# A Perceiver kernel of six sub-layers: the key blocks of two row tiles and the attention's bias sum made on GpSimd instead of VectorE

**Profiler page.** One profiled execution on the slowest core, in us unless ns is written; L12 is line 12 of the kernel. 1 busy time (PEld: TensorE's weight loads), 2 busy tenths in 40 slices (PEclk: granted clock), 3 DMA queues, 4 the chain that ended last, 5 costly groups with the idle time before them and its releaser, 6 DMA issues.

```text
span 808.3 us, 19928 instructions
## 1 busy us (share of the span) xinstructions
PE 620.7 (77%) x7375; PEld 268.1 (33%) x7375; DVE 740.1 (92%) x1724; ACT 665.5 (82%) x774; POOL 455.5 (56%) x266
## 2 busy tenths in 40 slices
PE   1566868776778877788877888788778759999598
PEld 0221223453543332233333333233233324444243
DVE  6979999999884699999999999999999999999852
ACT  3898995433478999999899999999999977999711
POOL 3000006120329999999999999999999960000000
PEclk9985578786858999998999999999999999999879
DMA  6344453000413225050432505043150533650001
GB/s 222 122 156 154 148 172 124 2 2 2 209 58 163 114 104 211 7 216 26 195 132 86 215 5 216 30 190 158 60 215 3 216 131 141 238 215 2 27 1 52
DMA packets 20060, 95.80 MB, mean 119 GB/s; under 512 B 7573, under 2 KB 12705, under 8 KB 15882
## 3 DMA queue, kind: packets, MB, share of 16 engines
q1 hardware_dynamic: 19978, 94.59, 30.2%
HBM read 90.13 MB, written 2.88 MB: 115 GB/s over the span
## 4 chain that ended last, share of the span: by engine, by line
DVE 35%; PE 21%; ACT 18%; issue 13%; POOL 8%; DMA 2%; SPq 1%; DVEq 1%; ACTq 0%; POOLq 0%
PE psG L1434 11%; DVE idx L670 10%; ACT hot L1092 9%; POOL hot L565 8%; DVE val L665 8%; DVE left L667 6%; ACT junk L1142 5%; PE psG L1478 4%; DVE xnT L848 3%; PE psK L1206 2%; DVE gst L845 1%; DMA pts_dram<-hot 1%; SPq L348 1%; DVE st L615 1%; ACT spread L973 1%
## 5 line engine op out<-in xcount | busy, mean ns | idle before, releaser
L1434 PE MATMUL psG<-hot,fcur 128*32 128x512 bf16 x6144 | 380.4, 397 | 91.9 <-ACT hot L1092 57.3
L565 POOL TENSOR_SCALAR hot<-spread,stepb 128x2048 uint8<-128x2048 f16 x216 | 421.9, 1986 | 15.2 <-DMA fcur<-feat 15.2
L1092 ACT ACTIVATE hot<-spread,stepb 128x2048 uint8<-128x2048 f16 x200 | 388.4, 1994 | 1.1 <-POOL hot L556 1.1
L1434 PEld LDWEIGHTS psG<-hot,fcur 128*32 128x32 bf16 x6144 | 157.8, 100 | 314.9 <-ACT hot L1092 77.8
L670 DVE FIND_INDEX8 idx<-val,key 128x8 uint32<-128x512 f32 x256 | 170.5, 685 | 0.0
L665 DVE MAX8 val<-left 128x8 f32<-128x512 f32 x192 | 122.6, 680 | 0.0
L848 DVE TENSOR_REDUCE xnT<-psG 128x512 f32 (+1 forms) x128 | 86.7, 677 | 21.2 <-ACT junk L1142 21.1
L667 DVE MATCH_REPLACE8 left<-val,left 128x512 f32<-128x512 f32 x128 | 85.5, 675 | 0.0
L1206 PE MATMUL psK<-pts 4*128 4x512 f32 x128 | 71.3, 680 | 18.0 <-DMA pts<-pts_dram 17.9
L835 DVE TENSOR_SCALAR hot<-spread,pos 128x2048 bf16<-128x2048 f16 x96 | 66.2, 746 | 0.1
L526 POOL COPY spread<-wkv 128x512 f32<-128x512 f32 x1 | 0.6, 610 | 113.2 <-DMA hot<-in_L_attn_Wo 113.2
(11 more groups left out here) (256 smaller groups left out, 559.5 us busy)
## 6 DMA issues: line engine op xcount, KB each, us to landing
spread<-idx_dram SPq DMA_DIRECT2D x16, 4096.0 KB, 11.7
spread<-in_ctx SPq DMA_DIRECT2D x16, 1024.0 KB, 4.8
fcur<-feat SPq DMA_DIRECT2D x16, 96.0 KB, 13.0
x<-in_x SPq DMA_DIRECT2D x1, 1024.0 KB, 5.3
hot<-in_L_attn_Wo SPq DMA_DIRECT2D x1, 1024.0 KB
hot<-in_L_attn_mask SPq DMA_DIRECT2D x1, 1024.0 KB, 6.6
hot<-in_L_attn_weight SPq DMA_DIRECT2D x1, 1024.0 KB, 8.8
key<-max_dram SPq DMA_DIRECT2D x16, 64.0 KB, 2.0
```

Of the source, the lines that this page charges most:

```text
L565: pool.tensor_scalar(low_bytes(i % 2, m), spread[:, slot, RG * D * i:RG * D * (i + 1)], SAT, stepb[:, m:m + 1], ALU.mult, ALU.add).then_in ...
L1092: act.activation(low_bytes(i % 2, m), spread[:, slot, RG * D * i:RG * D * (i + 1)], ACT.Identity, bias=stepb[:, m:m + 1], scale=SAT).then_ ...
L1434: mm = pe.matmul(psG[F * j:F * j + F, i % 4, :], fcur[:, slot, part, m, :], hot[:, i % 2, m, D * j:D * j + D], start=(part == 0 and m == O ...
```

**Timings so far.**

- time, median of three runs: 810.86 us (809.19 to 812.43)
- the profiled execution: its own time, its span: 810.01 us, 808.3 us
- TensorE, MATMUL: 620.7 us busy, 77%
- VectorE: 740.1 us busy, 92%
- ScalarE: 665.5 us busy, 82%
- GpSimd: 455.5 us busy, 56%
- chain that ended last, by engine: VectorE 35%, TensorE 21%, ScalarE 18%, issue 13%, GpSimd 8%

**Reference program.**

```python
# x = x + sublayer(layernorm(x), ...), six times
x = x + L0_xattn(layernorm(x), ctx)        # quantised matmul
x = x + L0_attn(layernorm(x), ...)         # the change is here
x = x + L0_ffn(layernorm(x), ...)          # four low-rank experts, top 2
x = x + L1_xattn(ctx, layernorm(x), ...)   # 32 nearest neighbours, gather, norm, max
x = x + L1_attn(layernorm(x), ...)         # block-masked matmul
x = x + L1_ffn(layernorm(x), ...)

def L0_attn(x, Wq_d, bq_d, W_qk, b_qk, Wkv_d, bkv_d, Wv_u, bv_u, Wo, bo):
    C_q = x @ Wq_d + bq_d
    C_kv = x @ Wkv_d + bkv_d
    q = (C_q @ W_qk + b_qk).reshape(b, s, 32, 4)
    scores = einsum('bqhd,bkd->bhqk', q, C_kv) / sqrt(4)
    attn = softmax(scores, axis=-1)
    V = (C_kv @ Wv_u + bv_u).reshape(b, s, 32, 16)
    out = einsum('bhqk,bkhd->bqhd', attn, V).reshape(b, s, 512)
    return out @ Wo + bo
```

**Patch.** The key blocks of tiles 2 and 3 and the sum of `x` and `bvo` leave VectorE's queue. GpSimd makes them, after `ek` and ahead of its wait for `bkeep`. The bias sum, one instruction over all four tiles before, is four instructions of one tile each, and the semaphore `a_bias` counts them; the sum of attention and `x` of tile t waits for the tile's own. GpSimd waits for the tile's latents, for the key blocks before its own, and, ahead of the bias sums, for the first four readers of `x` in the second layer norm.

```diff
--- before.py
+++ after.py
@@ -544,6 +544,20 @@
             e.then_inc(ek_up, 1)
 
 
+            def keys(t):
+                pool.wait_ge(a_r_sb, t + 1)
+                pool.wait_ge(a_k_sb, t)
+                k = crep[:, P * t:P * t + P].rearrange("p (j k) -> p j k", j=JB)
+                pool.tensor_tensor(cblk[:, t], k.unsqueeze(2).broadcast_to([P, JB, HR, S]),
+                                   head8[:, :].unsqueeze(1).unsqueeze(3).broadcast_to([P, JB, HR, S]), ALU.mult).then_inc(a_k_sb, 1)
+
+            keys(2)
+            keys(3)
+            pool.wait_ge(pre_sb, 5)
+            pool.wait_ge(xn_up[1], NT)
+            for t in range(NT):
+                pool.tensor_tensor(x[:, t, :], x[:, t, :], bvo[:, :], ALU.add).then_inc(a_bias, 1)
+
             pool.wait_ge(bkeep_up, 1)
             pool.wait_ge(ld["bw"], 16)
             for t in range(NT):
@@ -720,7 +734,7 @@
 
             def add_attention(t):
                 dve.wait_ge(a_w_ps, t + 1)
-                dve.wait_ge(a_bias, 1)
+                dve.wait_ge(a_bias, t + 1)
                 dve.tensor_tensor(x[:, t, :], psM[:, :], x[:, t, :], ALU.add).then_inc(x_up[2], 1)
 
             first_search(0, 0, 2)
@@ -732,11 +746,7 @@
             dve.wait_ge(a_b_ps, 1)
             dve.tensor_tensor(ckb.rearrange("p b (f d) -> p b f d", f=HG), psI[:, 0:B * HG * DKV].rearrange("p (b f d) -> p b f d", b=B, f=HG),
                               head4[:, :].unsqueeze(1).unsqueeze(3).broadcast_to([P, B, HG, DKV]), ALU.mult).then_inc(a_b_sb, 1)
-            dve.wait_ge(pre_sb, 5)
-            dve.tensor_tensor(x[:, :, :], x[:, :, :], bvo[:, :].unsqueeze(1).broadcast_to([P, NT, D]), ALU.add).then_inc(a_bias, 1)
             softmax_top(1)
-            keys(2)
-            keys(3)
 
             dve.wait_ge(bsum_ps, 1)
             dve.tensor_scalar(bkeep[:, :, :], psM[:, 0:NT * 16].rearrange("p (t a) -> p t a", t=NT), 0.0, None, ALU.is_gt).then_inc(bkeep_up, 1)
```

**Forecast.** The prediction took VectorE's queue to bound the attention: 4.47 us removed less 0.60 us given back leaves about 3.87 us, so 810.86 - 3.87 = 806.99, with handshakes 807.1 us, range 804.8 to 810.3.

**Effect.** The edit saved 0.51% of the run time.

The kernel after took 806.72 us (median of twelve runs, 805.43 to 809.78), the kernel before, in runs on the same chips, 811.06 us (808.48 to 812.66). The ratio is 0.9949 with a 95% interval of 0.9935 to 0.9962, so the change is worth 3.1 to 5.3 us; half a per cent lies inside that interval.

What follows compares the result with a forecast made beforehand.

Steps and rivals of the forecast that it cites:

- VectorE's queue bounds the attention, and 4.47 us leave it: Attention, 160 to 200 us: waits run almost wholly through VectorE; bias sum (2.20 us) and two key blocks (2.27 us) go.
- The rival, that TensorE gains from having tile 2's block early: TensorE's scores for tile 2: the whole gain comes from no longer standing 3.94 us ahead of them; no chance given.
- Part comes back as a wait for tile 1's scores: Tile 1's maxima could start at 170.26, but TensorE's scores end at 170.86: 0.60 us given back, about 3.87 us left.
- handshakes: Added semaphore handshakes: a little on top of 806.99 us, making 807.1 us.
- GpSimd delivers in time: GpSimd, idle 32.77 us before 177.34: blocks ready near 167.2 and 170.4, bias near 174.5, so nothing is late.
- The bias term: Four bias sums on GpSimd before the masking: estimated at 4.1 us, from four masking products taking 4.07 us.
- The two engines would not get in each other's way: VectorE beside GpSimd's moved operations in SBUF: no slowdown counted in the sum.
- a standstill of VectorE: SBUF conflict: VectorE stands still for GpSimd's 8.3 us of moved work, giving 815.3 us; chance of slower 0.06.
- What follows starts earlier by the same amount: After the attention, up to the load at 235.33: the gather loop starts earlier by the attention's gain and keeps its pace.

**Why the prediction was right.**

The forecast of 807.1 us (804.8 to 810.3) rests on five steps, the fourth of them left unsaid in the sum; the measured time is 806.72 us against 811.06 us.

**VectorE's queue bounds the attention, and 4.47 us leave it.** Right, and the main cause of the outcome. From VectorE's product for tile 1's key block to the first attention sum, 28.43 us went by in both traces of the kernel before and 24.75 us in both of the kernel after: 3.68 us won. Before, VectorE had no wait in this stretch. When VectorE was made to run the same three operations on a spare tile, with GpSimd still delivering the real ones, the stretch was 29.50 us and the time ratio to the kernel before 0.9998 (0.9975 to 1.0022): the gain was gone. The rival, that TensorE gains from having tile 2's block early, fell in the same run, as TensorE had the block early and took it without its 3.94 us wait. Nor did VectorE wait for these scores in the kernel before: they ended at 178.38, and it read them at 182.71. Moved alone, the key blocks won 2.29 us of the stretch and the bias sum 1.02 us. That is 0.37 less than the two together won, because TensorE's scores for tile 1 took 1.84 us in the trace of the bias sum alone and 1.44 in that of the whole change.

**Part comes back as a wait for tile 1's scores.** Right in kind, a little small in size. The forecast took 0.60 us, the end of the score matmuls at 170.86 less the old start of the bias sum's link at 170.26. But VectorE's next instruction had started as early as 170.18, and after the change the maxima start at 170.97, behind a shown wait of 0.70 us. Start to start, that gives back 0.79 us. The removed operations took 2.20 and 2.26 us of the queue, start to start, and 4.46 - 0.79 = 3.67 is the 3.68 of the trace. The forecast had 3.87. It then added a tenth of a microsecond for handshakes, for which this account leaves no room. The wait is TensorE's time and goes with its clock: with the bias sum moved alone, the scores ran in part at a granted clock of 0.50, and VectorE waited 0.97 us. It is also the new bound: in the kernel after, the chain of waits from 160 to 171 us runs through TensorE, with one step of ScalarE, and no more through VectorE. By that chain, taking still more off VectorE ahead of these scores would win nothing, which was not tried.

**GpSimd delivers in time.** Right. Its key products took 1.91 us each (2.1 was the estimate), the four bias sums 4.97 us (4.1). The blocks were ready at 167.09 and 170.23, the bias at 175.16, 13.4 us ahead of its first use at 188.56. The bias term was sized by the masking of the sparse weight, whose four instructions of the same shape take 4.07 us, and was 0.9 us too small; it lay off the chain. With seven eighths of this work left out, VectorE's stretch was 24.74 us, the same.

**The two engines would not get in each other's way.** The forecast put this at nothing in its sum and named a standstill of VectorE, for as long as GpSimd works, as the strongest way to be slower; it gave no reason from the rows for the nothing, so that this step came out right by luck. It holds for this kernel: VectorE's operations between 165 and 177 us kept their durations. The cause is the placement. In the kernel after, GpSimd starts as VectorE's last product with two SBUF operands ends (165.04 and 165.18), and from there to 175 us VectorE reads scores from PSUM or works on one long operand. Where the bias sum ran without the key blocks ahead of it, it met VectorE's products, and these took 1.56 and 1.35 us instead of 1.22 and 1.23. With the spare operations, two of VectorE's products took 3.43 us instead of 2.35, and GpSimd's bias sums 9.14 instead of 4.97. The Trainium skill, page "SBUF — State Buffer", section "Who interferes with whom", has the rule: a VectorE instruction with two SBUF inputs contends with a GpSimd instruction that reads SBUF, and the one issued second blocks. The trace agrees: the first bias sum, started with VectorE's 2.28 us spare sum already in work, took 3.40 us instead of 1.28, and of the two spare products the first took 1.22 us and the second, which met a bias sum that had waited for the first, 2.18 us.

**What follows starts earlier by the same amount.** Right in the mean of two traces of each kernel, 3.60 us from the product to the gather loop, and hidden in a single pair. In the first pair GpSimd's first block of the gather loop came only 2.14 us earlier; TensorE ran tile 3's output product at 1.2 GHz in the trace after (2.07 us, granted clock 0.50 from 202 to 206 us) and at 2.4 GHz in that before (1.12 us, granted clock back at 1.00 by 208 us). Traced again, the kernel after had it at 1.12 us and the kernel before at 1.57 us, and the stretch from the first attention sum to the loop was 45.5 us once and 46.9 to 47.0 us once in each kernel. The medians' 4.3 us, with an interval of 3.1 to 5.3, hold the 3.68 us of the trace. Whether some tenths more are won in the loop stays open: from its first GpSimd block to the first output store it took 557.03 and 556.89 us before, 555.96 and 557.11 us after.

**What to carry to other kernels.**

Read the chain of waits in the stage where the change acts, add up what leaves the bounding queue from start to start of the instructions, and subtract the wait that the next instruction will meet for another engine; an engine's idle 33 us at the right place is then worth more than its speed. Before work is handed to GpSimd, look at what VectorE runs in the same microseconds: here sums and products of two SBUF tiles collided with it, reductions and operations that read PSUM did not. A wait that another engine ends, as that for tile 1's scores, is a term of its own, and its size went with TensorE's clock. And compare traces by a stretch between two events of one engine, not by absolute times.

**What the runs showed of the hardware.**

- GpSimd's 128x512 float32 operations on SBUF differ with their operands: 1.28 us each for the bias sum, with two full operands, and 1.05 us for the masking with one broadcast operand. That the operands are the reason was not tried apart.
- TensorE's half clock between the attention and the loop moves between executions of one kernel, and 1.4 to 1.5 us move with it. The Trainium skill, page "TensorE: Matmul & The Clock Gate", section "What's actually happening", says that one kernel has different numbers of slow matmuls at its start from run to run. The trace shows the like in the middle of the kernel: the output product of the kernel after took 1.12 us in one trace and 2.07 us in the other.
- In each of the two runs of the kernel before and of the kernel after, a stretch of 28.43 and 24.75 us with over 20 operations on four engines repeated to 0.01 us, while the executions came to it up to 1.4 us apart.
